# A new table of lengths for the planner that orders all engines, and two biases added by one-row products instead of on GpSimd

## The chip, the cores and the metric

One core of one Trainium2 chip runs the whole program. The metric is the device time of one execution in microseconds (us). PE is TensorE, DVE is VectorE, ACT is ScalarE, POOL is GpSimd, SP is SyncE, which here only issues DMAs. A difference of about 0.5% (31 us) is what a measurement of this kernel can tell from no change.

## The reference

Four graph layers on 50000 nodes of 256 features, each added to its input and normalised over the features:

```python
edge_index = jnp.stack([src, dst])        # 12500 random edges, their reverses, 50000 loops
x = _layernorm(x + _L0_gnn_ref(x, edge_index, W1, b1, W2, b2, a))          # two mean-of-means products, PReLU
x = _layernorm(x + _L1_gnn_ref(x, src, dst, W_s, b_s, W_r, b_r, a_w, a_b)) # attention, 8 heads of 32
x = _layernorm(x + _L2_gnn_ref(x, edge_index, W, att_src, att_dst, bias, Wp, bp))  # attention, then a product
x = _layernorm(x + _L3_gnn_ref(x, edge_index, W, att_src, att_dst, bias))  # attention, ReLU, division by the norm
```

All arithmetic is float32. In layer 1 the message of an edge is `sent_proj[senders]` with `sent_proj = nodes @ W_s + b_s`; the weights of the messages of a node sum to one, so `b_s` comes out once in every row. In layer 2 the row is `(agg + bias) @ Wp + bp`, whose constant part is `bias @ Wp + bp`.

## The kernel before

The edges make two kinds of rows. Nodes with no random edge need only matrix products: they are 49 **dense** tiles of 512 rows (`nd`), and each goes through all four layers by itself. The other rows are 50 **linked** tiles of 512 slots (`ng`, K = 4 chunks of 128), and go through seven **passes**: passes 0 to 2 and the first part of 3 are the hops of layer 0, passes 3, 4 and 5 end with the tables of the next layer, passes 4, 5 and 6 are the attentions of layers 1, 2 and 3. A pass starts when the one before has stored its tables. Inside a pass a running row is handed from chunk to chunk: in passes 0 to 3 PE writes a chunk's sums (line 1059), ACT copies one row of them (line 1316), and PE goes on; in passes 4 to 6 PE writes (line 1168), DVE multiplies the row into the next chunk (lines 2032 to 2035), and PE goes on.

The order of work on every engine is fixed when the program is built. `schedule` and `dense_parts` give a `Plan` some ten thousand parts, each with its engine, its length in us, the parts it needs, and a rank. Linked parts have the rank of their tile; dense parts have a rank above a million, so they fill what is left. `Plan.run` plays a list schedule with these lengths, and the order in which parts start is the order in which each engine's instructions are written. At run time nothing is reordered: an instruction whose semaphore is late holds up all behind it on its engine. Six of the eight PSUM banks are a ring that all products share, filled and emptied in that order.

Names that matter: `half_product` (line 974) makes one half of a tile's product with a 256-wide weight, `ws` for the messages and `wr` for the receivers in pass 3. `wp0`, `wp1` (line 1178) are the last product of layer 2 in pass 5. `xb` (line 2419) is an addition on POOL over a whole tile, in pass 3 of `bs_c`, the bias of layer 1, and in pass 4 of `bc`, the constant part of layer 2. It stands between a tile's normalisation, whose result is already turned for the next products, and the store of the tile as the next pass's residual (`xst`).

```python
# in schedule: a hop of the carried row, and the addition of a bias
put(("T", f"hop{k}", q), 0.6 if p < 3 else 1.1, into + behind)
put(("G", "xb", q), 2.5, here("Ttp0", "Ttp1"))
```

Of the kernel before, what the change touches and what calls it, by code (L numbers as in the profile page):

```python
# [6 lines left out]
P = 128  # L7
# [46 lines left out]
class Plan:  # L54
# [3 lines left out]
    HOP = 0.12  # L58
# [10 lines left out]
    def run(self):  # L69
# [38 lines left out]
        while left:  # L108
# [15 lines left out]
            end[x] = s + length + landing  # L124
# [13 lines left out]
def dense_parts(plan, nd):  # L138
# [14 lines left out]
    for t in range(-1, nd + 5):  # L153
        add(("V", "sums", t), 0.8, [("S", "sq21", t - 2), ("V", "bq1", t - 2), ("V", "ratio", t - 1), ("S", "sq3", t - 3), ("S", "sqn", t - 4), ("S", "squ", t - 5), ("S", "root", t - 2),
                                    ("V", "t31", t - 4), ("V", "hd1", t - 5), ("V", "ratio", t - 2), ready])
        add(("S", "root", t), 0.5, [("V", "sums", t), ("V", "mo", t - 1)])
        add(("V", "ratio", t), 1.0, [("S", "root", t), ("V", "ud", t - 6), ("V", "mo", t - 1), ("S", "ln", t - 7)])
        add(("V", "mo", t), 0.8, [("V", "bny1", t), ("V", "ratio", t), ("V", "ta1", t - 2)])
    for d in range(nd):
        add(("G", "xin", d), 5.2, [spots, ("T", "x0", d - 2), ("T", "x1", d - 2)], landing=2.5)  # L160
        for c in range(2):
            add(("T", "x", d), 0.6, [("G", "xin", d), ready], h=c, bank="ring", emptied=[("S", f"xt{c}", d)])
            add(("S", "xt", d), 0.58, [("T", f"x{c}", d), ("T", "w21", d - 2), ("V", "yb", d - 2)], h=c)
            add(("T", "w1", d), 1.85, [("S", "xt0", d), ("S", "xt1", d)], h=c, bank="ring", emptied=[("S", f"rx{c}", d), ("V", f"h{c}", d)])
            add(("S", "rx", d), 0.68, [("T", f"w1{c}", d), ("V", "yb", d - 2)], h=c)
            add(("V", "h", d), 0.75, [("S", f"rx{c}", d)], h=c)
            add(("T", "w2", d), 1.85, [("V", "h0", d), ("V", "h1", d)], h=c, bank="ring", emptied=[("V", f"ux{c}", d)])
            add(("V", "ux", d), 0.75, [("T", f"w2{c}", d), ("T", "l11", d - 2), ("T", "l21", d - 2), ("T", "y1r1", d - 2)], h=c)
            add(("S", "nr", d), 0.75, [("V", f"ux{c}", d), ("T", "w21", d)], h=c)
            add(("T", "y1r", d), 0.6, [("V", "yb", d)], h=c, bank="ring", emptied=[("V", f"bny{c}", d)])  # L170
            add(("V", "bny", d), 0.8, [("T", f"y1r{c}", d), ("V", "mo", d - 1)], h=c)
# [30 lines left out]
def schedule(nd, ng, raw):  # L202
# [72 lines left out]
    for p in range(7):  # L275
# [9 lines left out]
        for i in range(ng):  # L285
# [2377 lines left out]
```

## Time and profile before

| what | us |
|---|---|
| median of 3 runs (6196.66 to 6226.3) | 6215.0 |
| profiled execution, own time | 6183.49 |
| profiled execution, span | 6181.1 |
| PE busy in the span | 4421.3 (72%) |
| DVE busy | 3879.9 (63%) |
| POOL busy | 3400.3 (55%) |
| ACT busy | 3049.0 (49%) |

The profiled execution is 31.5 us (0.5%) under the median of the runs. No engine is busy all the time, and the shares are means over passes with different limits, so the profile is read pass by pass: setup to 198 us, pass 0 to 842, pass 1 to 1740, pass 2 to 2350, pass 3 to 3392, pass 4 to 4460, pass 5 to 5352, pass 6 to the end.

### The profile page before, as it was taken

The numbers are of one execution on the slowest core, as the hardware profiler recorded it, in microseconds if no ns is written. First come the engines' busy times: TensorE is split into PE (matmuls) and PEld (weight loads), VectorE is DVE, ScalarE is ACT, GpSimd is POOL, SyncE is SP. The second block draws the span as 40 slices with busy tenths as digits, with TensorE's granted clock in tenths as the row PEclk, the third lists the DMA queues.
The fourth block names the chain that finished last, engine by engine and source line by source line (L and its number), as shares of the span: only waits on it lengthen the run. The fifth ranks groups of instructions, "written<-read, shape, count | busy, mean of one in ns | idle before, by whom it ended". The sixth has DMA issues, their size and how long they took to land. (4 is left out here: it accounts for less than half of the span.)

```text
span 6181.1 us, 78807 instructions
## 1 busy us (share of the span) xinstructions
PE 4421.3 (72%) x19370; PEld 3218.1 (52%) x19370; DVE 3879.9 (63%) x10667; ACT 3049.0 (49%) x8955; POOL 3400.3 (55%) x2982
## 2 busy tenths in 40 slices
PE   0334336768988778888888889888878988655554
PEld 0111113435655556667766666666667777543333
DVE  8422112224556557778877687877777777578786
ACT  0122223334567676666665455555545545355555
POOL 1566764553346556666664565666543333276775
PEclk9555558889999899999999888888889999655555
DMA  1466632223345454545443454444334444344443
GB/s 37 159 232 221 204 106 95 96 92 117 110 137 181 155 169 169 179 174 178 171 167 121 147 167 155 161 156 160 120 120 151 151 150 143 118 149 147 149 149 100
DMA packets 360218, 905.76 MB, mean 147 GB/s; under 512 B 69943, under 2 KB 144159, under 8 KB 359770
## 3 DMA queue, kind: packets, MB, share of 16 engines
q1 hardware_dynamic: 249578, 626.47, 29.0%
q0 software_dynamic: 110192, 274.25, 14.7%
q8 instruction: 166, 2.72, 0.2%
q14 instruction: 282, 2.31, 0.1%
HBM read 565.74 MB, written 340.13 MB: 147 GB/s over the span
## 5 line engine op out<-in xcount | busy, mean ns | idle before, releaser
L1059 PE MATMUL psum<-got,sf 128*128 128x256 f32 x1600 | 640.6, 489 | 686.9 <-issue 404.6
L2310 POOL DMA_INDIRECT got<-hop,end_i x600 | 632.9, 1055 | 697.5 <-PE psum L1059 436.8
L2310 POOL DMA_INDIRECT got<-tab,end_i x600 | 683.0, 1138 | 388.8 <-PE psum L1168 219.7
L1059 PEld LDWEIGHTS psum<-got,sf 128*128 128x128 f32 x1600 | 320.8, 229 | 964.8 <-issue 733.6
L1168 PE MATMUL psum<-got,sf 128*128 128x264 f32 (+2 forms) x1200 | 480.1, 491 | 384.3 <-DVE got L2035 282.2
L1316 ACT COPY got<-psum 1x256 f32<-1x256 f32 x796 | 281.2, 353 | 612.6 <-remote 258.4
L1168 PEld LDWEIGHTS psum<-got,sf 128*128 128x128 f32 x1200 | 240.2, 242 | 504.5 <-DVE got L2035 333.2
L1961 DVE TENSOR_TENSOR res<-psum,own 128x512 f32<-128x512 f32 x300 | 206.5, 688 | 430.9 <-remote 129.2
L1302 ACT CAST sf<-s 128x512 f32<-128x512 uint8 x350 | 214.9, 615 | 506.3 <-DVE s L1950 215.8
L1206 ACT ACTIVATE squares<-res,l_sv 128x256 f32<-128x256 f32 x600 | 297.2, 496 | 245.4 <-DVE l_sv L1936 203.6
L1354 ACT ACTIVATE res<-res,l_mo 128x256 f32<-128x256 f32 x600 | 310.6, 588 | 128.3 <-DVE l_mo L1924 128.0
L1194 ACT COPY xl_t<-psum 128x512 f32<-128x512 f32 x400 | 217.8, 584 | 249.6 <-remote 126.5
L1320 ACT ACTIVATE res<-res,invc 128x256 f32<-128x256 f32 x600 | 270.9, 498 | 123.7 <-DVE res L1961 67.6
L987 PE MATMUL psum<-xl_t,w 128*128 128x512 f32 x400 | 209.5, 672 | 122.8 <-ACT xl_t L1194 97.9
L965 PE MATMUL psum<-ident,res 128*128 128x128 f32 x1600 | 237.1, 296 | 82.1 <-ACT res L1354 34.9
L2338 POOL DMA_INDIRECT out<-hd,didx x196 | 205.4, 1048 | 134.9 <-ACT hd L1267 78.7
L2390 POOL TENSOR_TENSOR l_mo<-l_mo,power 128x4 f32<-128x4 f32 x150 | 169.9, 1133 | 198.6 <-DVE l_mo L1992 196.9
L2423 POOL DMA_INDIRECT out<-res,out_i x200 | 207.1, 1036 | 124.2 <-ACT res L1354 68.1
L2310 POOL DMA_INDIRECT x_in<-in_x,didx x196 | 204.8, 1045 | 124.0 <-PE psum L965 65.5
L965 PEld LDWEIGHTS psum<-ident,res 128*128 128x128 f32 x1600 | 198.1, 152 | 142.7 <-ACT res L1354 46.6
L2310 POOL DMA_INDIRECT own<-in_x,own_i x200 | 202.8, 1014 | 124.7 <-issue 67.1
L2310 POOL DMA_INDIRECT got<-in_x,src_i x200 | 203.5, 1017 | 61.5 <-issue 59.4
(508 smaller groups left out, 12946.2 us busy)
## 6 DMA issues: line engine op xcount, KB each, us to landing
own<-hop SPq DMA_DIRECT2D x150, 512.0 KB
x_t<-res SPq DMA_DIRECT2D x150, 512.0 KB
xo<-x_t SPq DMA_DIRECT2D x150, 512.0 KB
hop<-res SPq DMA_DIRECT2D x100, 512.0 KB
tab<-tab SPq DMA_DIRECT2D x50, 536.0 KB
own<-tab SPq DMA_DIRECT2D x50, 536.0 KB
r_t<-rec_b SPq DMA_DIRECT2D x50, 528.0 KB
rec_b<-r_t SPq DMA_DIRECT2D x50, 528.0 KB
```

The costliest lines, as they stand in the source:

```text
L965: i = T.transpose(o[:, k * P:(k + 1) * P], src[:, k, c * P:(c + 1) * P], ident[:])
L987: i = T.matmul(o, w1[:, c, f * P:(f + 1) * P], rows_t[:, c, :], start=(c == 0), stop=(c == 1))
L1059: T.matmul(o, sf_of(q)[:, k * P:(k + 1) * P], got_of(q)[:, k * FEAT:(k + 1) * FEAT], start=(p < 3), stop=True).then_inc(at("l_agg"), 1)
L1168: T.matmul(bank(3 + k % 2)[:, 0:g.ext], sf_[:, k * P:(k + 1) * P], got_of(q)[:, k * g.width:k * g.width + g.ext], start=True, stop=True).t ...
L1194: S.copy(dst, filled_bank(eng, name, q)[:, 0:dst.shape[1]]).then_inc(at("s_out"), 1)
L1206: i = S.activation(squares[:, k, :], src[:, k, :], ACT.Square, bias=bias, scale=scale, accum_out=acc[:, k:k + 1])
L1302: S.copy(sf_of(q), s8_of(q)[:, 0:ROWS]).then_inc(at("l_sf"), 1)
L1316: S.copy(got_of(to)[0:1, c * FEAT:(c + 1) * FEAT], bank(3 + h // 2)[0:1, (h % 2) * FEAT:(h % 2 + 1) * FEAT]).then_inc(at("l_carry"), 1)
L1320: m = S.mul(res_of(q)[:, k, :], res_of(q)[:, k, :], invc[:, k, i:i + 1])
L1354: m = S.activation(res_of(q)[:, k, :], res_of(q)[:, k, :], ACT.Identity, bias=l_mo[:, par, 7, k:k + 1], scale=l_mo[:, par, 6, k:k + 1])
L2310: eng.indirect_dma_start(out=dst, out_offset=None, in_=table, in_offset=bass.IndirectOffsetOnAxis(ap=idx, axis=0), bounds_check=rows_ - 1, ...
L2423: eng.indirect_dma_start(out=out, out_offset=bass.IndirectOffsetOnAxis(ap=out_i[:, k, i:i + 1], axis=0), in_=res_of(q)[:, k, :], in_offset ...
```

## The change

Three things change. Most lengths in the planner's table become shorter, a few longer. A result's delay gets its own table (`LAG`): it no longer keeps the engine, only the part that needs the result. And `xb` is gone: `b_s` enters the message table as a product of a row of ones with the bias row ahead of the two real products, and `bc` enters the product of pass 5 the same way, so no bias is left to add afterwards and `xst` waits for the normalisation alone.

```diff
-    HOP = 0.12
+    HOP = 0.05
+    LAG = {"T": 0.16, "S": 0.1, "V": 0.08, "G": 0.0, "Y": 0.0}
...
-            end[x] = s + length + landing
+            end[x] = s + length + landing + self.LAG[e]
...
-            add(("T", "w2", d), 1.85, [("V", "h0", d), ("V", "h1", d)], h=c, bank="ring", emptied=[("V", f"ux{c}", d)])
+            add(("T", "w2", d), 1.73, [("V", "h0", d), ("V", "h1", d)], h=c, bank="ring", emptied=[("V", f"ux{c}", d)])
...
-                if p < 5:
-                    put(("G", "xb", q), 2.5, here("Ttp0", "Ttp1"))
-                put(("Y", "xst", q), 0.35, here("Snorm" if p == 5 else "Gxb"), landing=3.0)
+                put(("Y", "xst", q), 0.35, here("Snorm"), landing=3.0)
...
-                    put(("T", f"agg{k}", q), 0.6, here("Vlead" if k == 0 else f"Vagg{k - 1}", "Ssel") + bank_)
-                    put(("V", f"agg{k}", q), 0.78 if p != 5 else 0.5, here(f"Tagg{k}", me))
+                    put(("T", f"agg{k}", q), {4: 0.46, 5: 0.3, 6: 1.03}[p], here("Vlead" if k == 0 else f"Vagg{k - 1}", "Ssel") + bank_)
+                    put(("V", f"agg{k}", q), {4: 0.75, 5: 0.4, 6: 0.68}[p], here(f"Tagg{k}", me))
...
-        def half_product(eng, name, q, h, rows_t, w, width=FEAT):
+        def half_product(eng, name, q, h, rows_t, w, width=FEAT, bias=None):
...
+                if bias is not None:
+                    T.matmul(here, one_row[:], bias[0:1, :], start=True, stop=False)
                 for c in range(2):
-                    i = T.matmul(here, rows_t[:, c, k * P:(k + 1) * P], w[:, c, :], start=(c == 0), stop=(c == 1))
+                    i = T.matmul(here, rows_t[:, c, k * P:(k + 1) * P], w[:, c, :], start=(c == 0 and bias is None), stop=(c == 1))
...
-                    m = T.matmul(here, zt[:, k * P:(k + 1) * P], wp[:], start=True, stop=True)
+                    T.matmul(here, one_row[:], bc[0:1, :], start=True, stop=False)
+                    m = T.matmul(here, zt[:, k * P:(k + 1) * P], wp[:], start=False, stop=True)
...
-            elif name == "xb":
...
-                G.tensor_tensor(res_of(q), res_of(q), over((bs_c if p == 3 else bc)[:], K), ALU.add).then_inc(at("l_xb"), 1)
...
-                    eng.wait_ge(at("l_xb"), q - stop_a + 1)
+                    eng.wait_ge(at("l_ln"), ln_of(q) + 1)
```

Each linked tile gets 4 one-row products in pass 3 and 4 in pass 5, 400 in all; 100 POOL additions go. Some setup tensors also change places, without work in the passes.

The order that comes out differs on every engine. On PE in pass 3, before, between two hops of the carried row (`psum<-own,ident` and `psum<-got,sf`; `ws,xl_t` and `wr,xl_t` are the tables' products, `h_t,w` the second product of a dense tile, `x_in` its first transposes):

```order
L1056 MATMUL psum<-own,ident 128x256
L1059 MATMUL psum<-got,sf 128x256
L974 MATMUL psum<-ws,xl_t 128x256 x4
L974 MATMUL psum<-wr,xl_t 128x256 x4
L974 MATMUL psum<-ws,xl_t 128x256 x4
L974 MATMUL psum<-wr,xl_t 128x256 x4
L1056 MATMUL psum<-own,ident 128x256
L1059 MATMUL psum<-got,sf 128x256
L1008 MATMUL psum<-h_t,w 128x512 x2
```

At a like place in the change on PE (`bs,one_row` is the one-row product):

```order
L1059 MATMUL psum<-own,ident 128x256
L1062 MATMUL psum<-got,sf 128x256
L975 MATMUL psum<-bs,one_row 128x256
L977 MATMUL psum<-ws,xl_t 128x256 x2
L975 MATMUL psum<-bs,one_row 128x256
L977 MATMUL psum<-ws,xl_t 128x256 x2
L977 MATMUL psum<-wr,xl_t 128x256 x4
L975 MATMUL psum<-bs,one_row 128x256
L977 MATMUL psum<-ws,xl_t 128x256 x2
L975 MATMUL psum<-bs,one_row 128x256
L977 MATMUL psum<-ws,xl_t 128x256 x2
L977 MATMUL psum<-wr,xl_t 128x256 x4
```

The four products of a tile's tables still stand in one block between two hops, with four one-row products inside it.

On PE in pass 5, before, a stretch of one linked tile (`got,sf` is the carried chain, `fm,sm` and `own,sm` spread the attention terms, `wp,lgt` is the last product of layer 2):

```order
L1159 MATMUL psum<-fm,sm 128x4 x4
L1168 MATMUL psum<-got,sf 128x132
L1133 MATMUL psum<-own,sm 128x8 x4
L1168 MATMUL psum<-got,sf 128x132
L1008 MATMUL psum<-h_t,w 128x512 x2
L965 MATMUL psum<-ident,z 128x128 x4
L1008 MATMUL psum<-h_t,w 128x512 x2
L965 MATMUL psum<-ident,res 128x128 x8
L1178 MATMUL psum<-wp,lgt 128x256 x4
```

And in the change, from the last rows of pass 4 into pass 5 (`w,t3t` is the last product of a dense tile, `t2w,xl_t` the table product of pass 4):

```order
L977 MATMUL psum<-t2w,xl_t 128x136 x8
L977 MATMUL psum<-w,t3t 128x256 x8
L1136 MATMUL psum<-own,sm 128x8 x8
L1142 MATMUL psum<-ident,dm 4x128 x4
L1148 MATMUL psum<-ident,fmax 128x4 x4
L1162 MATMUL psum<-fm,sm 128x4 x4
L1142 MATMUL psum<-ident,dm 4x128 x4
L1171 MATMUL psum<-got,sf 128x132
```

That `w,t3t` row is the last dense product of the program: pass 5 has no dense rows left on PE. Counted by the two halves of a dense tile's second product (`h_t,w`) among the carried rows of the passes, the order of before has 6, 17, 14, 7 and 5 dense tiles in passes 1 to 5, and that of the change 4, 20.5, 17, 7.5 and 0 (the mean of the two halves). In neither has pass 6 any.

On POOL in pass 4, before, two linked tiles (`got` are the gathers, `l_mo` the power for the normalisation, `own,pp` the tile's own weighting, `res,bc` the addition `xb`):

```order
L2310 DMA got<-tab,end_i 128x256 x4
L2390 TENSOR_TENSOR l_mo<-l_mo,power 128x4
L2413 TENSOR_TENSOR own<-own,pp 128x4x256
L2414 COPY own<-pp 128x4x8
L2419 TENSOR_TENSOR res<-res,bc 128x1024
L2310 DMA got<-tab,end_i 128x256 x4
```

and in the change:

```order
L2394 TENSOR_TENSOR l_mo<-l_mo,power 128x4
L2417 TENSOR_TENSOR own<-own,pp 128x4x256
L2418 COPY own<-pp 128x4x8
L2314 DMA got<-tab,end_i 128x256 x4
L2394 TENSOR_TENSOR l_mo<-l_mo,power 128x4
```

The tile's large addition no longer stands between its weighting and the next gathers.

## Rows read from the trace of the kernel before

**Rows 1.** The page's first line.

```profile
span 6181.1 us, 78807 instructions
```

**Rows 2.** Stretches (passes 1b to 6): length, busy time by engine, granted clock, DMA.

```profile
core 0: us, PE busy (x) PEld busy (x) DVE busy (x) ACT busy (x) POOL busy (x), PEclk, DMA share, GB/s
...
1390.00:1740.00 350.00, 323.43 (x1313) 224.66 (x1314) 170.79 (x385) 184.58 (x475) 108.48 (x109) 0.98 0.32 107
1740.00:2350.00 610.00, 488.86 (x1947) 342.66 (x1946) 346.03 (x987) 430.61 (x1379) 345.87 (x340) 0.93 0.50 165
2350.00:3392.00 1042.00, 895.43 (x3913) 707.33 (x3912) 823.74 (x1747) 638.76 (x1793) 639.76 (x451) 0.94 0.48 168
3392.00:4460.00 1068.00, 924.37 (x4993) 698.82 (x4992) 830.67 (x2403) 562.13 (x1576) 641.17 (x459) 0.86 0.45 151
4460.00:5352.00 892.00, 760.68 (x4056) 621.82 (x4054) 653.99 (x2313) 446.23 (x1368) 334.54 (x313) 0.90 0.42 141
5352.00:6181.00 829.00, 445.34 (x1600) 308.52 (x1600) 621.79 (x1900) 436.71 (x1550) 547.34 (x503) 0.52 0.43 138
```

**Rows 3.** Last step of dense tiles: ns least/median/most, first and last start.

```profile
L1267 ACT ACTIVATE hd<-hd,d_sh,d_r x196: 583/586/630, 1698.0 to 5286.8; 128x256 f32<-128x256 f32 x196
```

**Rows 4.** PE groups of dense tiles, the costliest and the cheapest of eight.

```profile
L1008 PE MATMUL psum<-h_t,w 128*128 128x512 f32 x392 | 203.5, 648 | 4.3 <-issue 3.8 <-DVE h_t L1790 0.6
L1015 PE MATMUL psum<-ident,y1t 128*128 128x128 f32 x392 | 57.7, 280 | 1.6 <-DVE y1t L1805 1.6
```

**Rows 5.** PE in order of time in pass 3: start, us, instructions.

```profile
3014.06 1.89 PE L974 MATMUL psum<-ws,xl_t 128*128 128x256 f32 x8
3015.79 1.89 PE L974 MATMUL psum<-wr,xl_t 128*128 128x256 f32 x8
```

**Rows 6.** PE products of 128 and of 8 rows, 16 columns: busy us, mean ns.

```profile
L1156 PE MATMUL psum<-rec_b,sm 128*128 128x16 f32 x400 | 80.9, 278 | 1.3 <-DVE rec_b L2118 1.1
L1157 PE MATMUL psum<-ident,lgt 8*128 8x16 f32 x400 | 83.4, 282 | 0.0
```

**Rows 7.** POOL's operations on whole tiles: busy us, mean ns, idle before.

```profile
L2419 POOL TENSOR_TENSOR res<-res,bs_c 128x1024 f32<-128x1024 f32 x50 | 128.8, 2576 | 73.5 <-PE psum L965 68.6 <-ACT res L1354 4.5
L2419 POOL TENSOR_TENSOR res<-res,bc 128x1024 f32<-128x1024 f32 x50 | 126.1, 2523 | 128.2 <-PE psum L965 128.1
L2407 POOL TENSOR_TENSOR z<-z,aw 128x1024 f32<-128x1024 f32 x34 | 83.4, 2452 | 65.3 <-DVE z L2012 65.1
L2413 POOL TENSOR_TENSOR own<-own,pp 128x1024 f32<-128x1024 f32 x50 | 113.4, 2269 | 93.8 <-ACT pp L1390 93.7
```

**Rows 8.** POOL and DVE in order of time, at one place in pass 4.

```profile
3582.84 2.35 POOL L2419 TENSOR_TENSOR res<-res,bc 128x1024 f32<-128x1024 f32 x1
3582.97 3.31 DVE L2099 TENSOR_TENSOR_SCAN fmax<-opn,fmax,lgt 8x512 f32<-8x512 f32 x1
```

**Rows 9.** DVE groups in passes 3 and 4: busy us, mean ns.

```profile
L1933 DVE SCALAR_TENSOR_TENSOR res<-res,xo 128x256 f32<-128x256 f32 x400 | 212.3, 585 | 3.4
L2150 DVE TENSOR_TENSOR got<-got,pp 128x1024 f32<-128x1024 f32 x50 | 91.4, 1827 | 12.4 <-ACT pp L1390 12.4
L2151 DVE COPY got<-pp 128x32 f32<-128x32 f32 x50 | 48.8, 976 | 0.0
```

**Rows 10.** The same lines: ns least/median/most, first and last start.

```profile
L2099 DVE TENSOR_TENSOR_SCAN fmax<-opn,fmax,lgt x49: 1271/1272/3307, 3447.7 to 4405.7; 8x512 f32<-8x512 f32 x49
L1933 DVE SCALAR_TENSOR_TENSOR res<-res,xo x400: 412/420/5473, 2384.3 to 4443.6; 128x256 f32<-128x256 f32 x134
L2150 DVE TENSOR_TENSOR got<-got,pp x50: 1195/1914/2718, 3444.1 to 4420.5; 128x1024 f32<-128x1024 f32 x50
L2151 DVE COPY got<-pp x50: 161/182/2362, 3445.3 to 4421.7; 128x32 f32<-128x32 f32 x50
```

**Rows 11.** PE's waits in pass 6.

```profile
PE psum L1168 <- DVE got L2035: 259.1, 67, 7.0
```

**Rows 12.** A PE product of the carried chain of pass 6.

```profile
L1168 PE MATMUL psum<-got,sf 128*128 128x260 f32 x400 | 236.5, 693 | 266.8 <-DVE got L2035 261.7 <-issue 5.1
```

More of the change, by code:

```diff
@@ L161, in dense_parts @@
         for c in range(2):
[L162 to L166, printed above, removed]
@@ L315, in schedule @@
             b = ring("sf", q)
-            put(("S", "sel", q), 0.61, ready + prior("Ssel") + gone(b, {x: [chunk[x]] for x in range(7)}))
+            put(("S", "sel", q), 0.52, ready + prior("Ssel") + gone(b, {x: [chunk[x]] for x in range(7)}))
             if p >= 3:
@@ L335, in schedule @@
                     if p < 3:
-                        put(("V", f"sum{h}", q), 0.69, held[h] + here("Gown" if p == 0 else "Yown") + room)
-                        put(("S", f"mean{h}", q), 0.8, here(f"Vsum{h}"))
+                        put(("V", f"sum{h}", q), 0.61, held[h] + here("Gown" if p == 0 else "Yown") + room)
+                        put(("S", f"mean{h}", q), 0.81, here(f"Vsum{h}"))
                     else:
-                        put(("V", f"x1a{h}", q), 0.96, held[h] + here("Yxo") + room)
+                        put(("V", f"x1a{h}", q), 0.79, held[h] + here("Yxo") + room)
             means = here("Smean0", "Smean1")
@@ L363, in schedule @@
-                put(("G", "rs", q), 1.05, here("Vsv") + [("S", "norm", q - 2)] * (i >= 2))
-                put(("V", "sh", q), 0.2, here("Grs"))
-                put(("S", "norm", q), 2.1, here("Vsh"))
+                put(("S", "sqv", q), 1.98, total + [("V", "sv", q - 2)] * (i >= 2))
+                put(("V", "sv", q), 0.07, here("Ssqv") + [("V", "sh", q - 2)] * (i >= 2))
+                put(("G", "rs", q), 1.28, here("Vsv") + [("S", "norm", q - 2)] * (i >= 2))
+                put(("V", "sh", q), 0.07, here("Grs"))
@@ L684, in build_program @@
             zeros = tb("zeros", [lanes, half * P])
-            (seg, src_r, raw_r, last_r, inv_r, open_r, other_r, total_r, host_r, own_r, out_r, want_r) = (
-                tb(f"row_{t}", [lanes, half, P]) for t in ("seg", "src", "raw", "last", "inv", "open", "other", "total", "host", "own", "out", "want"))
+            (seg, src_r, raw_r, last_r, inv_r, open_r, other_r, total_r, host_r, own_r) = (
+                tb(f"row_{t}", [lanes, half, P]) for t in ("seg", "src", "raw", "last", "inv", "open", "other", "total", "host", "own"))
             def reused(t, s):
@@ L1457, in vector_prep @@
             V.memset(awb[:], 0.0)
-            V.tensor_tensor(br[:], br[:], bs_raw[:], ALU.add)
             done(V.memset(t3b[:], 0.0))
```

193 lines of the change are left out of this document (99 added, 94 removed).

## The prediction

> **What bounds the kernel now.** I read the table of stretches first, one row for each pass [rows 2]. The reader is to see three things in it. From 1390 us to 5352 us PE is busy 323.43/350 = 92%, 488.86/610 = 80%, 895.43/1042 = 86%, 924.37/1068 = 87% and 760.68/892 = 85% of the time, at a granted clock of 0.86 to 0.98; no other engine is busier in any of these stretches, though in passes 3 and 4 DVE follows with 79% and 78%. In pass 6 PE is at 54% and at a clock of 0.52, the lower of its two levels, and DVE leads with 621.79/829 = 75%. POOL has its highest share of these in pass 6 (66%), and in passes 3 and 4 about 60%. Second, the last step of the dense tiles: the last starts at 5286.8 us [rows 3], so the filler runs out where pass 6 begins, and pass 6 is carried chain alone. Third, the waits: in pass 6 PE waits 259.1 us for the row that DVE hands on [rows 11]. So passes 2 to 5 are limited by PE with DVE close behind, and what PE does not use there, 610 + 1042 + 1068 + 892 - 3069.34 = 543 us, is the room that a better order has.
>
> **Dense tiles moved.** One dense tile costs PE 23.8 us: eight groups from 57.7 to 203.5 us [rows 4] that add up to 1168 us, over 49 tiles. By the counts in the section on the change, pass 1 loses 2 tiles, pass 2 gains 3.5, pass 3 gains 3, pass 4 gains 0.5, and pass 5 loses its 5. At each pass's present share of PE (for pass 1 that of its second part) that is -2 x 23.8/0.92 = -52, +3.5 x 23.8/0.80 = +104, +3 x 23.8/0.86 = +83, +14, and -5 x 23.8/0.85 = -140 us: +9 us together. Moving the filler earlier is worth nothing by itself. The dense gathers and stores on POOL move with the tiles, in passes where POOL is idle 40% of the time; what they are queued ahead of is the next tile's gather, which runs a tile or more ahead.
>
> **One-row products.** Passes 3 and 5 get 200 each. No row has one row against 256 columns. The nearest is the same product with 128 rows: eight instructions for four products start 3015.79 - 3014.06 = 1.73 us ahead of the next block [rows 5], 0.216 us an instruction and two instructions a product, 0.43 us. That few rows make it shorter is not seen: with 8 rows a product takes 282 ns, with 128 rows 278 ns [rows 6]. So 200 x 0.43 = 86 us of PE in each of the two passes. The lower end is 0: PE has 147 us idle in pass 3 and 131 us in pass 5, and a one-row product that falls there costs nothing. The upper end is 86/0.86 + 86/0.85 = 201 us, idle time growing in proportion. I take the plain 172 us, since these products stand in blocks of PE work and not in the gaps. The new table's own 2.16 and 1.30 allow half of that; I go by the rows.
>
> **The addition on POOL goes.** It is 128.8 + 126.1 = 254.9 us on POOL [rows 7], and nothing is queued there that PE or DVE waits long for; freeing POOL alone I cost at nothing, and SP's earlier store too (the slot it frees is three tiles away, and nothing but the end of the pass waits for it). What it does to DVE is in the rows. At 3582.84 us the addition starts, at 3582.97 us DVE's scan, which takes 3.31 us in place of its median of 1.27 [rows 8, 10]. Taken over passes 3 and 4: the mean of the row additions is 585 ns against a median of 420, 400 times (66 us); the weighting 1827 against a least of 1195, 50 times (32 us); the copy behind it 976 against a median of 182, 50 times (40 us); that is 138 us by which DVE's operations are stretched [rows 9, 10]. Of POOL's whole-tile operations shown, the removed one is 254.9 of 451.7 us [rows 7], so I give it 56% of the stretch: 78 us. DVE is at 79% there and hands PE the carried rows, so I take all 78 us as a gain; the bounds are 0 (it lies in DVE's idle time) and 138 us (all of it was this addition's).
>
> **The order.** The old lengths are longer than the rows on PE: 1.85 us in the table for four products that take 1.73 [rows 5], 7%. A plan that fills PE with such lengths leaves 7% of it empty when it runs: 0.07 x 3612 us of passes 2 to 5 are 253 us. I take half, 125 us, because waits that no table foresees stay (gathers, the stretched operations of POOL that remain, the clock). The lower end is 0, the upper 253. In pass 6 the old table has 0.6 us for a product that takes 693 ns [rows 12], so the order there is made for a faster chain than the real one, and DVE is idle 829 - 622 = 207 us of it. I take a fifth, 40 us; between 0 and 100. Its order keeps the same parts, so no more.
>
> **The sum.** +9 + 172 - 78 - 125 - 40 = -62 us against the profiled execution's span of 6181.1 us [rows 1] (own time 6183.49): about 6120 us. The median of the runs is 31.5 us above that execution, so on medians 6215 - 62 = 6153, say 6150 us. By pass I expect pass 2 to grow to 660 to 700 us and pass 3 to 1080 to 1160 us, pass 4 to shrink to 990 to 1050 us, pass 5 to 780 to 840 us and pass 6 to about 790 us.
>
> **The rivals.**
> *PE becomes the bound of pass 3 (slower).* Pass 3 gets 71 us of dense work and 86 us of one-row products: 895 + 71 + 86 = 1052 us of PE work in a pass that lasts 1042 us now. If the order gains nothing and PE's share stays at 86%, pass 3 lasts 1223 us; with the price at 201 us and nothing but the stretch gained, +9 + 201 - 78 = +132, with no stretch gained +210: 6347 to 6425 us. For it speaks that PE is already the busiest engine there; against it that its idle time has a cause which the change removes in part. It decides when pass 3 lasts more than 1200 us.
> *Pass 5 loses its clock.* Without dense tiles PE has 761 - 5 x 23.8 + 86 = 728 us of work there, at a clock of 0.90. Pass 6, which has no dense tiles either, runs at 0.52. Should pass 5 be granted 0.70, the work becomes 936 us and the pass 130 us longer than I expect: 6280 us. Against it: from 2350 us to 4460 us the clock held at 0.86 and above at a like PE share.
> *The addition held DVE for longer than its share.* If all of the 138 us of stretch were its own, and the rest as in the forecast, +9 + 172 - 138 - 165 = -122: 6093 us. For it: its means of 2576 and 2523 ns are the longest of POOL's whole-tile operations [rows 7]; against it: DVE's weighting and copy lie beside POOL's own weighting too.
> The Trainium skill, "SBUF — State Buffer", section "Who interferes with whom", has it that a DVE operation with two inputs from SBUF and a GpSimd operation that reads SBUF exclude each other for a whole instruction, whichever came second. By that each of the 100 additions could hold DVE for its full 2.35 us, an estimate of 235 us, and the total would be 5996 us. The stretched scan agrees with it in kind.
> *Gains and costs cancel.* The order gives half of what I take (62 + 20 us): +9 + 172 - 78 - 82 = +21, 6236 us.
> *The order closes most of the gaps.* All of the 253 us and 100 us of pass 6: +9 + 172 - 78 - 353 = -250, 5965 us. For it: the room is 543 us. Against it: many of the waits are of the chain itself.
>
> **How the numbers follow.** My forecast gets 0.36, the order that closes most 0.12, the longer hold 0.07, cancelling 0.17, the PE bound 0.20, the clock 0.08. A measurement here tells 0.5%, 31 us, from no change. Faster by more (below 6184 us): 0.12, 0.07 and most of the 0.36, 0.50. Within 0.5%: the cancelling case and the edges of its neighbours, 0.21. Slower: the PE bound, the clock, and what is left of the cancelling case, 0.29. The range leaves out the worse half of the PE bound and the best of the closing order: 5970 to 6340 us. The forecast's own is 6090 to 6184 us.
>
> **What would show it.** Right: no whole-tile addition on POOL, the row additions of passes 3 and 4 back at a mean near 420 to 500 ns, the one-row products at two instructions of about 0.216 us each, dense work over by the end of pass 4, pass 5 shorter, PE's share in pass 3 at 90% or more. Wrong: pass 3 beyond 1200 us, pass 5 not shorter or at a lower clock, pass 6 unchanged at 829 us, or DVE still stretched, by the POOL operations that stay.

## The result, and the profile after

The changed kernel takes 6446.0 us (median of 8 runs, 6443.15 to 6453.98), the kernel before 6213.2 us beside it (8 runs): a ratio of 1.0376, with a 95% interval of 1.0358 to 1.0395. It is 3.8% slower, 233 us. The forecast was 6150 us, and 6446 us lies beyond its range too.

The first line of the changed kernel's page, and its stretches (passes 2 to 6, with the columns of [rows 2]). Here and below each pass begins as far ahead of its first gather as in [rows 2]; pass 4, for one, 11 us ahead of the first gather from its table, which starts at 3403 us before and at 3568 us here:

```profile
span 6435.7 us, 80163 instructions
```

```profile
1655.00:2327.00 672.00, 553.45 (x2191) 396.55 (x2190) 385.74 (x1117) 472.13 (x1526) 369.84 (x360) 0.91 0.47 153
2327.00:3557.00 1230.00, 1125.32 (x4648) 803.32 (x4647) 817.40 (x1939) 700.77 (x1977) 544.75 (x432) 0.95 0.42 146
3557.00:4588.00 1031.00, 961.89 (x5234) 740.02 (x5232) 834.24 (x2574) 608.85 (x1760) 525.41 (x418) 0.88 0.48 158
4588.00:5624.00 1036.00, 932.74 (x3816) 673.10 (x3816) 543.72 (x1924) 336.48 (x956) 284.65 (x266) 0.74 0.34 114
5624.00:6435.00 811.00, 440.55 (x1600) 307.33 (x1600) 627.08 (x1900) 439.55 (x1550) 563.64 (x503) 0.52 0.43 141
```

Beside [rows 2] the reader is to see that pass 1 ends 85 us earlier, and that passes 3 and 5, the two that got one-row products, are longer by 188 and 144 us. In pass 5 PE is busy 932.74/1036 = 90% of the time, with fewer instructions than before (3816 against 4056) and at a granted clock of 0.74 where it was 0.90. Its busy time grew while its instructions went down, so the instructions themselves became longer, or stand further apart.

Where, the order of time shows. PE in pass 3, one half of the message table (start, us, what, instructions), and under it the weight loads (PEld) of the same place, with the idle time ahead of them in brackets:

```profile
2901.99 0.69 PE L975 MATMUL psum<-bs,one_row 1*128 1x256 f32 x2
2902.61 1.13 PE L977 MATMUL psum<-ws,xl_t 128*128 128x256 f32 x4
2903.67 0.69 PE L975 MATMUL psum<-bs,one_row 1*128 1x256 f32 x2
2904.30 1.13 PE L977 MATMUL psum<-ws,xl_t 128*128 128x256 f32 x4
2905.26 1.89 PE L977 MATMUL psum<-wr,xl_t 128*128 128x256 f32 x8
```

```profile
2899.95 1.70 PEld L977 LDWEIGHTS psum<-wr,xl_t 128*128 128x128 f32 x8
2901.99 0.29 PEld L975 LDWEIGHTS psum<-bs,one_row 1*128 1x128 f32 x2 [0.33 <-issue]
2902.61 0.73 PEld L977 LDWEIGHTS psum<-ws,xl_t 128*128 128x128 f32 x4 [0.33 <-issue]
2903.67 0.29 PEld L975 LDWEIGHTS psum<-bs,one_row 1*128 1x128 f32 x2 [0.33 <-issue]
```

Starts are what counts here, not durations, since products overlap. The half lasts 2905.26 - 2901.99 = 3.27 us; without the two one-row products it took 1.73 [rows 5]. A one-row product has its two instructions in 2902.61 - 2901.99 = 0.62 us, 0.31 each in place of 0.216. The `ws` products behind it pay too: four instructions in 1.06 us, where 0.87 would do. The second fence says why: the load of a `bs,one_row` product starts in the same instant as the product (2901.99), and so does that of the `ws` product behind it (2902.61); loads between products of 128 rows run ahead (the eight of `wr` start at 2899.95, 0.22 us before their products).

In the last product of layer 2, in pass 5, every other product has one row, and this is PE there, the first half at the high level of the clock (granted 0.96), and right behind it, after a fall at 5116.25 us, at the low one (0.50):

```profile
5113.93 0.69 PE L1181 MATMUL psum<-bc,one_row 1*128 1x256 f32 x2 [0.73 <-issue]
5114.56 0.70 PE L1182 MATMUL psum<-wp,lgt 128*128 128x256 f32 x2
...
5116.43 0.64 PE L1171 MATMUL psum<-got,sf 128*128 128x132 f32 x2
5117.01 1.22 PE L1181 MATMUL psum<-bc,one_row 1*128 1x256 f32 x2
5118.15 1.22 PE L1182 MATMUL psum<-wp,lgt 128*128 128x256 f32 x2
...
5121.47 0.65 PE L1171 MATMUL psum<-got,sf 128*128 128x132 f32 x2
```

The half takes 2.50 us (5113.93 to 5116.43), then 4.46 us (5117.01 to 5121.47). Eight instructions at 0.216 us are 1.73 us.

The other steps, in rows that answer to [rows 3], [rows 7], [rows 9, 10] and [rows 11]:

```profile
L1271 ACT ACTIVATE hd<-hd,d_sh,d_r x196: 583/586/627, 1703.5 to 4625.3; 128x256 f32<-128x256 f32 x196
L2417 POOL TENSOR_TENSOR own<-own,pp 128x1024 f32<-128x1024 f32 x50 | 123.8, 2476 | 153.2 <-ACT pp L1394 153.0
L1937 DVE SCALAR_TENSOR_TENSOR res<-res,xo 128x256 f32<-128x256 f32 x400 | 189.2, 528 | 3.4
L2154 DVE TENSOR_TENSOR got<-got,pp 128x1024 f32<-128x1024 f32 x50 | 63.8, 1276 | 9.1 <-ACT pp L1394 8.8
L2155 DVE COPY got<-pp 128x32 f32<-128x32 f32 x50 | 49.9, 998 | 0.0
PE psum L1171 <- DVE got L2039: 235.2, 60, 8.6
```

The last step of dense work starts at 4625 us, 37 us into pass 5; before, it went on almost to the end of that pass. Of POOL's whole-tile operations the weighting of pass 4 (113.4 us in [rows 7], 123.8 here) and that of pass 3 are left; the addition is gone. DVE's row additions came down from 585 to 528 ns and the weighting from 1827 to 1276; the copy behind it did not (976, now 998). The wait of pass 6 is 235.2 us instead of 259.1.

### The profile page after: what moved, and what is told of

The parts are those of the page before. It is cut to its first block and busy times, and to the rows that moved or that the text cites. A ratio compares the mean times of both kernels' runs of the same rounds, so it can differ in the third digit from the quotient of the medians.

```text
span 6435.7 us, 80163 instructions
## 1 busy us (share of the span) xinstructions
PE 4868.6 (76%) x20170; PEld 3428.7 (53%) x20170; DVE 3776.3 (59%) x10667; ACT 3066.9 (48%) x8955; POOL 3166.5 (49%) x2882
## 5 line engine op out<-in xcount | busy, mean ns | idle before, releaser
L1062 PEld LDWEIGHTS psum<-got,sf 128*128 128x128 f32 x1600 | 324.4, 229 | 969.3 <-issue 770.6
L1171 PEld LDWEIGHTS psum<-got,sf 128*128 128x128 f32 x1200 | 262.7, 258 | 429.7 <-DVE got L2039 286.6
L1198 ACT COPY xl_t<-psum 128x512 f32<-128x512 f32 x400 | 230.8, 583 | 402.8 <-PE psum L966 247.5
L966 PE MATMUL psum<-ident,res 128*128 128x128 f32 x1600 | 286.3, 311 | 19.2 <-ACT res L1363 6.6
L2399 POOL TENSOR_TENSOR l_ss<-l_ss,power 128x4 f32<-128x4 f32 x50 | 59.1, 1183 | 479.7 <-DVE l_ss L2216 479.7
L983 PE MATMUL psum<-t3w,xl_t 128*128 128x268 f32 x800 | 269.6, 470 | 0.9 <-ACT xl_t L1198 0.8
L966 PEld LDWEIGHTS psum<-ident,res 128*128 128x128 f32 x1600 | 226.2, 162 | 82.1 <-issue 40.7
```

Of the source, the lines that this page charges most:

```text
L966: i = T.transpose(o[:, k * P:(k + 1) * P], src[:, k, c * P:(c + 1) * P], ident[:])
L983: m = T.matmul(o, rows_t[:, c, k * P:(k + 1) * P], w[:, c, :], start=(c == 0), stop=(c == 1))
L1062: T.matmul(o, sf_of(q)[:, k * P:(k + 1) * P], got_of(q)[:, k * FEAT:(k + 1) * FEAT], start=(p < 3), stop=True).then_inc(at("l_agg"), 1)
L1171: T.matmul(bank(3 + k % 2)[:, 0:g.ext], sf_[:, k * P:(k + 1) * P], got_of(q)[:, k * g.width:k * g.width + g.ext], start=True, stop=True).t ...
L1198: S.copy(dst, filled_bank(eng, name, q)[:, 0:dst.shape[1]]).then_inc(at("s_out"), 1)
```

## The experiments

Three explanations were put to the test. **Price theory:** a product whose weights fill fewer rows of PE than its neighbours' cannot have its load hidden, so one-row products cost far more than 0.43 us, and their neighbours pay with them. **Clock theory:** pass 5 got long because its dense tiles left and the clock fell. **Order theory:** the new order is worse in itself.

The runs were made in three groups of four, each beside the kernel before, whose medians were 6209.8, 6154.7 and 6140.8 us. So ratios are compared, and 1% is 62 us. The passes' lengths and clocks are from the profiled executions.

### The bias products from 128 rows

```diff
-        one_row = sb("one_row", [1, P])
+        one_row = sb("one_row", [P, P])
...
-            V.memset(one_row[:], 1.0)
+            V.memset(one_row[:], 1.0 / P)
...
-                    T.matmul(here, one_row[:], bias[0:1, :], start=True, stop=False)
+                    T.matmul(here, one_row[:], bias[:], start=True, stop=False)
...
-                    T.matmul(here, one_row[:], bc[0:1, :], start=True, stop=False)
+                    T.matmul(here, one_row[:], bc[:], start=True, stop=False)
```

> The changed kernel, with each bias product made from 128 rows (weights all 1/128, the bias repeated in all rows) in place of one row; the same products in the same order. Price theory (a one-row product costs more than its own two instructions, since the weight loads around it no longer run ahead): instructions at 0.216 us again, a half product of pass 3 at 2.6 us in place of 3.27, one of pass 5 at 1.73 in place of 2.50 at the high clock; 68 us of pass 3 and 77 to 100 us of pass 5 come back, about 6290 us. Clock theory (the dense tiles gone from pass 5 let the clock fall there): instructions change nothing of it, pass 5 stays near 950 us, 6350 us or more. Order theory (the new order itself is worse): 6446 us within 40.

Measured: 6154.1 us, ratio 0.9915 [0.9889, 0.9941], 0.85% faster than before and 0.0461 (286 us) under the changed kernel, by the same number of instructions in the same order; the price theory's 6290 us was 136 us too high. PE and its loads in pass 3, then passes 3 and 5:

```profile
2910.20 0.59 PE L975 MATMUL psum<-bs,one_row 128*128 128x256 f32 x2
2910.63 1.03 PE L977 MATMUL psum<-ws,xl_t 128*128 128x256 f32 x4
2911.50 0.59 PE L975 MATMUL psum<-bs,one_row 128*128 128x256 f32 x2
2911.93 1.03 PE L977 MATMUL psum<-ws,xl_t 128*128 128x256 f32 x4
2912.79 1.89 PE L977 MATMUL psum<-wr,xl_t 128*128 128x256 f32 x8
```

```profile
2909.99 0.41 PEld L975 LDWEIGHTS psum<-bs,one_row 128*128 128x128 f32 x2
2910.42 0.84 PEld L977 LDWEIGHTS psum<-ws,xl_t 128*128 128x128 f32 x4
```

```profile
2312.00:3455.00 1143.00, 1034.36 (x4645) 827.77 (x4644) 817.83 (x1935) 699.18 (x1975) 550.04 (x432) 0.96 0.45 157
4481.00:5326.00 845.00, 725.61 (x3816) 614.45 (x3816) 540.66 (x1922) 336.01 (x953) 281.16 (x266) 0.86 0.42 140
```

The half takes 2912.79 - 2910.20 = 2.59 us, and the loads start 0.21 us ahead of their products. Pass 3 gives back 87 us (68 expected) and pass 5 191 us, about twice what the starts at the high clock explain: there the clock came back too, from 0.74 to 0.86. The order theory falls, and the clock theory in its form ("instructions change nothing of it").

The Trainium skill, "TensorE: Matmul & The Clock Gate", section "Step-by-step: what each phase is for", says that the next loads are pulled ahead of running products if their row groups don't conflict or if they go to the background buffer, and that the number of rows doesn't matter for a load's time. The loads agree with the second: the median load of a `bs,one_row` product takes 184 ns from one row and 190 ns from 128. The price lay in when a load may start, and for that the rows did matter here: in the lines shown it starts 0.21 us ahead of its product with 128 rows, and not ahead at all from one row to 128.

### The parts of the change apart

The bias part alone: the planner of before with only the parts of `xb` taken out, and the changed kernel's program (the edit of the program is that of the section on the change).

```diff
-                if p < 5:
-                    put(("G", "xb", q), 2.5, here("Ttp0", "Ttp1"))
-                put(("Y", "xst", q), 0.35, here("Snorm" if p == 5 else "Gxb"), landing=3.0)
+                put(("Y", "xst", q), 0.35, here("Snorm"), landing=3.0)
```

> The order table of the kernel before (its lengths, its hop of 0.12, no delays), the whole-tile additions on POOL taken out, both biases through one-row products: the bias part of the change alone. Price theory: 172 us of plain products and about 150 us of lost overlap, less the 117 us by which DVE's operations are stretched less, so some 200 us slower than before, 6350 to 6430 us, pass 5 longer even with its dense tiles in it. Clock theory: pass 5 keeps five dense tiles and its clock of about 0.9, so most of the loss is gone: about 6270 us. Order theory: 6215 us or less.

Measured: 6462.2 us, ratio 1.0408 [1.0376, 1.0439], above the price theory's 6350 to 6430 us. Pass 5 keeps its dense tiles here and is the longest of all: 1127 us, PE busy 1025, at a clock of 0.75. So dense tiles don't hold the clock of this pass up, and it is low with one-row products, with dense tiles or without them.

The order part alone: the program of before, with the new planner and the parts of `xb` in it.

```diff
-                put(("Y", "xst", q), 0.35, here("Snorm"), landing=3.0)
+                if p < 5:
+                    put(("G", "xb", q), 2.5, here("Ttp0", "Ttp1"))
+                put(("Y", "xst", q), 0.35, here("Snorm" if p == 5 else "Gxb"), landing=3.0)
...
-                    put(("T", f"tab{k}", q), {3: 2.16, 4: 0.93, 5: 0.9}[p], ...
+                    put(("T", f"tab{k}", q), {3: 1.73, 4: 0.93, 5: 0.9}[p], ...
-                    put(("T", f"wp{h}", q), 1.3, ...
+                    put(("T", f"wp{h}", q), 0.87, ...
```

> The new order table, with the biases added on POOL as before (the table gets 1.73 and 0.87 us for the products that lose their bias, and the additions' parts back): the order part of the change alone. Price theory: the changed kernel less 172, less 150, plus the 117 us of stretch that come back: 6200 to 6260 us, pass 5 at 800 us with its clock low as in the changed kernel but less work. Clock theory: pass 5 stays above 900 us without its dense tiles, 6300 us or more. Order theory (the new order is worse in itself): 6350 us or more; if the order is worth what the prediction gave it, 6050 us.

Measured: 6090.2 us, ratio 0.9808 [0.9772, 0.9845]: the new order by itself is worth 1.9%, 119 us, more than the price theory gave it. Its passes 3 to 5:

```profile
2306.00:3386.00 1080.00, 952.47 (x4242) 756.47 (x4242) 876.89 (x1938) 692.72 (x1974) 667.04 (x481) 0.95 0.48 166
3386.00:4518.00 1132.00, 989.19 (x5238) 758.86 (x5237) 904.35 (x2574) 609.74 (x1756) 642.59 (x471) 0.86 0.43 144
4518.00:5272.00 754.00, 640.70 (x3416) 538.08 (x3416) 542.64 (x1924) 334.27 (x960) 276.09 (x265) 0.83 0.48 157
```

Pass 5 without dense tiles and without one-row products takes 754 us. Its clock is 0.83, a little under the 0.90 of before, but the pass is 138 us shorter, not longer.

The planner of before with products from 128 rows (both edits above) closes the square:

> The order table of the kernel before without the additions, with both biases through products from 128 rows. If order and price add up, the new order is worth 120 us here as it is with the additions (6210 to 6090), so 6154 + 120 = 6274 us. If the price alone decides and the new order is worth as little as with one-row products (6462 to 6446), 6462 - 292 = 6170 us. Clock theory: pass 5, which keeps its five dense tiles here, runs at 0.90 or more.

Measured: 6160.0 us, ratio 0.9997 [0.9974, 1.0021], that is 6208 us on the first group's scale, between the two forecasts. The new order is worth 1.9% with the additions, 0.8% with products of 128 rows, and 0.3% with one-row products, the last not clear of noise. It may be that an order gives back less the more PE has to do; no run shows it. Pass 5 has its dense tiles here, a clock of 0.86 and 958 us; 0.90 was expected by the clock theory.

### The whole price

The biases are left out altogether: neither `b_s` in the table of pass 3 nor the constant part in pass 5 is added.

```diff
-                    half_product(eng, name, q, h, rows_t, ws, bias=bs)
+                    half_product(eng, name, q, h, rows_t, ws)
...
-                    T.matmul(here, one_row[:], bc[0:1, :], start=True, stop=False)
-                    m = T.matmul(here, zt[:, k * P:(k + 1) * P], wp[:], start=False, stop=True)
+                    m = T.matmul(here, zt[:, k * P:(k + 1) * P], wp[:], start=True, stop=True)
```

> The changed kernel without the 400 one-row products and without the additions: the biases b_s of the third pass's table and b_p of the projection are left out. What it is faster than the changed kernel by is the whole price of the one-row products as they stand. Price theory: 322 us (172 plain and 150 of lost overlap), about 6125 us, pass 3 at 970 us and pass 5 at 800. If the products cost 0.43 us each and the rest is order or clock: 172 us, about 6275 us.

Measured: 5997.5 us, ratio 0.9659 [0.9629, 0.9688].

```profile
2311.00:3389.00 1078.00, 955.98 (x4246) 758.10 (x4245) 798.58 (x1936) 694.63 (x1975) 551.03 (x432) 0.95 0.48 166
3389.00:4420.00 1031.00, 962.26 (x5235) 740.13 (x5233) 832.93 (x2577) 609.17 (x1761) 520.78 (x418) 0.89 0.48 158
4420.00:5182.00 762.00, 638.16 (x3416) 529.92 (x3416) 536.15 (x1924) 336.40 (x954) 282.09 (x266) 0.85 0.46 156
```

Against it the one-row products cost 1.0376 - 0.9659 = 0.0717, 445 us, more than the 322 expected; products of 128 rows 0.0256, 159 us; and the additions on POOL (the run with the order alone) 0.0149, 93 us, all of it in pass 4 (1132 against 1031 us; in pass 3 2 us). The two kernels of the last difference were planned with slightly different lengths, so it holds a little of the order as well. Pass 3, expected at 970 us, takes 1078.

### How few rows are few, and what is paid for

```diff
-        one_row = sb("one_row", [1, P])
+        one_row = sb("one_row", [64, P])
...
-            V.memset(one_row[:], 1.0)
+            V.memset(one_row[:], 1.0 / 64)
...
-                    T.matmul(here, one_row[:], bias[0:1, :], start=True, stop=False)
+                    T.matmul(here, one_row[:], bias[0:64, :], start=True, stop=False)
...
```

> The changed kernel with 64 rows (weights 1/64) in place of one. If any count below 128 loses the overlap of the weight loads, as one row does, instructions start 0.30 to 0.32 us apart and the time is 6446 us within 30. If the price is one of very few rows, they start 0.216 us apart, 6154 us within 30. Something between says that the price grows with the rows missing.

Measured: 6400.7 us, ratio 1.0389 [1.0361, 1.0416], the same as with one row. PE in pass 3, and pass 5:

```profile
2910.21 0.70 PE L975 MATMUL psum<-bs,one_row 64*128 64x256 f32 x2
2910.83 1.13 PE L977 MATMUL psum<-ws,xl_t 128*128 128x256 f32 x4
...
2913.49 1.89 PE L977 MATMUL psum<-wr,xl_t 128*128 128x256 f32 x8
```

```profile
4546.00:5578.00 1032.00, 923.29 (x3816) 664.75 (x3816) 543.08 (x1924) 336.88 (x958) 285.34 (x266) 0.75 0.35 115
```

The half takes 3.28 us. Half of the rows are as bad as one.

One product of 512 columns for each bank, in place of two of 256:

```diff
-                if bias is not None:
-                    T.matmul(here, one_row[:], bias[0:1, :], start=True, stop=False)
+                if bias is not None and k % 2 == 0:
+                    T.matmul(o, one_row[:], bias[0:1, :].unsqueeze(1).to_broadcast([1, 2, FEAT]), start=True, stop=False)
...
```

> The changed kernel with one one-row product of 512 columns for each bank (the bias read twice) in place of two of 256: the same columns, half the instructions and half the changes between one row and 128. If the price sits at each instruction's weight load or at each change, half of the 292 us comes back, about 6300 us. If a one-row product streams slower by the column, 6446 us.

Measured: 6287.8 us, ratio 1.0194 [1.0161, 1.0227]. Of the 0.0461 between one row and 128 rows 0.0182 came back, 40%, where half was expected: the price goes with instructions and changes, not with columns. Pass 5's clock stays at 0.75.

Which of the two, the changed kernel's trace tells when it is read instruction by instruction: it goes with the changes. The two instructions of a one-row product are not alike. The second one's load starts 0.21 us ahead of it, as the loads between products of 128 rows do (medians 213 and 214 ns); only where the count of rows changes, from 128 to one or back, does a load start with its product (2 ns). The instruction ahead of such a change takes 0.30 to 0.31 us to the next start and the one behind it 0.32, in place of 0.216. So a change costs about 0.2 us at the high clock, and a one-row product among others has two. With 64 rows the figures are the same, and with 512 columns the extra at a change is the same 0.1 us on either side (0.52 and 0.53 us, where the instructions of 128 rows and 512 columns start 0.43 us apart).

Three bf16 pieces of each bias (their sum is the fp32 value) in a tile of 128 rows, one instruction in place of two:

```diff
-        one_row = sb("one_row", [1, P])
+        one_row = sb("one_row", [P, P], mybir.dt.bfloat16)
+        bs3 = sb("bs3", [P, FEAT], mybir.dt.bfloat16)
...
+            V.memset(one_row[:], 1.0 / 32)
...
+            def in_pieces(pieces, whole):
+                done(V.tensor_copy(pieces[:], whole[:]))
+                rest = whole
+                for parts in (((32, 64), (64, 128)), ((64, 128),)):
+                    for lo, hi in parts:
+                        done(V.tensor_tensor(att_tmp[lo:hi, :], rest[lo:hi, :], pieces[lo:hi, :], ALU.subtract))
+                        done(V.tensor_copy(pieces[lo:hi, :], att_tmp[lo:hi, :]))
+                    rest = att_tmp
+                done(V.memset(pieces[96:128, :], 0.0))
...
```

> The new order, each bias cut into three bf16 pieces that add up to it exactly, in rows 0 to 31, 32 to 63 and 64 to 95 (zeros below), times bf16 weights of 1/32 in 128 rows: one instruction a product in place of two. Products of 128 rows in fp32 cost 6154 - 5998 = 157 us for all 400; if the price goes with the time of the instructions, a quarter of that, about 40 us, so 6040 us. If a change of type beside fp32 products loses the overlap of the loads as one row does, 0.1 us each at 800 places, 6100 us or more.

Measured: 6032.1 us, ratio 0.9794 [0.9765, 0.9823]. PE in pass 3:

```profile
2930.45 0.27 PE L976 MATMUL psum<-bs,one_row 128*128 128x256 bf16 x1
2930.56 1.03 PE L978 MATMUL psum<-ws,xl_t 128*128 128x256 f32 x4
2931.43 0.27 PE L976 MATMUL psum<-bs,one_row 128*128 128x256 bf16 x1
```

The bias product takes 0.11 us, and the fp32 products behind it keep their 0.87: a change of type costs nothing here. Passes 3 and 5 take 1090 and 793 us, 12 and 31 more than without any bias: 43 us, near the 40 expected (by the ratios, which lie in different groups, 84). At 0.9794 it is not to be told from the order alone (0.9808).

### What lowers the clock of pass 5

To the kernel with products from 128 rows each of them is added a second time, at half the weight:

```diff
-            V.memset(one_row[:], 1.0 / P)
+            V.memset(one_row[:], 0.5 / P)
...
                     T.matmul(here, one_row[:], bias[:], start=True, stop=False)
+                    T.matmul(here, one_row[:], bias[:], start=False, stop=False)
...
                     T.matmul(here, one_row[:], bc[:], start=True, stop=False)
+                    T.matmul(here, one_row[:], bc[:], start=False, stop=False)
```

> The new order with every bias product from 128 rows done twice (weights of 1/256): as much time on PE in passes 3 and 5 as the one-row products took, but from full rows. The products cost 157 us once, so 314 us and a ratio of 1.015 to 1.018 if the price adds up. Pass 5: if its low clock in the changed kernel (0.74, against 0.86 with products of 128 rows) comes of how long PE works, it is 0.74 to 0.78 here too and the pass is near 900 us; if it comes of the few rows, 0.85 or more and near 850 us.

Measured: 6271.7 us, ratio 1.0229 [1.0180, 1.0279]. Pass 5:

```profile
4527.00:5445.00 918.00, 795.85 (x4216) 674.39 (x4216) 539.41 (x1922) 335.79 (x953) 281.66 (x266) 0.89 0.39 129
```

The second set of products cost 0.0314 by the ratios, which lie in different groups, where the first cost 0.0256; passes 3 and 5 together got 151 us longer by it, and 148 by the first. The clock is 0.89, with PE busy 87% of the pass. So 158 us more work on PE than without any bias (796 against 638) did not lower the clock. The four kernels with few-row products in pass 5 (one row in either order, 64 rows, 512 columns) lie at 0.74 to 0.75, and those with 128 rows or none at 0.83 to 0.89 with the new order, with the old one at 0.86. PE's share is 90 to 91% in the four and 84 to 87% in the others.

The traces show where the clock falls. In pass 5 of the changed kernel it goes from the high to the low level 33 times, 11 of them with a one-row product begun in the 3 us before; with 64 rows it is 10 of 34, with 512 columns 16 of 33, with one row in the old order 31 of 49. With fp32 products from 128 rows, once, twice and in the old order, it is none of 31, 27 and 39. And it stays low for longer: 536 us of the pass in the changed kernel, 232 with 128 rows. So falls right behind the bias products come only where these have few rows. Why was not settled, nor why pass 3, with as many of them, keeps 0.95.

### Few-row products that were there before

The logits of pass 4 come in by products of 8 rows, between products of 128 [rows 6]. The rows below are set to zero once, and all 128 are used:

```diff
-                        m = T.matmul(o[:, k * w:(k + 1) * w], lgt[0:g.heads, par, k * P:(k + 1) * P], ident[0:g.heads, 0:w], start=False, stop=True)
+                        m = T.matmul(o[:, k * w:(k + 1) * w], lgt[:, par, k * P:(k + 1) * P], ident[:, 0:w], start=False, stop=True)
```

In the kernel before, this edit alone:

> The kernel before, its order and additions as they are, with the 8-row logits made from 128 rows: the one edit alone. Price theory: the spread logits of pass 4 shorten by 40 to 75 us of PE work; pass 4 was held by PE (87%) and by DVE (78%) both, so 20 to 60 us of it, a ratio of 0.990 to 0.997. If few rows cost nothing beyond their instructions, 1.000.

Measured: 6112.0 us, ratio 0.9940 [0.9904, 0.9976], within the price theory's 0.990 to 0.997. Pass 4 is 1038 us instead of 1068.

On top of the bf16 pieces:

> The kernel with biases in bf16 pieces, and in pass 4 the 400 instructions that bring 8 rows of logits against an 8-row identity made from 128 rows (the rows below are set to zero once). They are few-row products that the kernel had before. If the price holds for these too, an alternating pair of products, which takes about 0.62 us a chunk now, takes 0.25 to 0.4, and 200 chunks give back 40 to 75 us of pass 4, where PE is 93% busy: a ratio near 0.970 where the bf16 kernel had 0.979. If pass 4 is held by DVE's chain, nothing: 0.979.

Measured: 6005.4 us, ratio 0.9774 [0.9730, 0.9818]. PE in pass 4, of the changed kernel, then of this one:

```profile
4013.94 0.39 PE L1160 MATMUL psum<-ident,lgt 8*128 8x16 f32 x2
4014.26 0.40 PE L1159 MATMUL psum<-rec_b,sm 128*128 128x16 f32 x2
```

```profile
3927.92 0.37 PE L1160 MATMUL psum<-rec_b,sm 128*128 128x16 f32 x2
3928.14 0.38 PE L1161 MATMUL psum<-ident,lgt 128*128 128x16 f32 x2
```

Starts of these products, of two instructions each, 0.32 us apart became 0.22. Against the kernel with bf16 pieces PE's busy time in pass 4 fell from 960 to 895 us and the pass from 1028 to 1002. In the ratio that is 0.2%, less than the 0.9% expected and not clear of noise: what else holds pass 4 took most of it.

With the table told the lengths of these products:

> The kernel before this one, with the order table told the lengths that its products now have (1.95 us for the half product with bias, 1.08 for the projection, 1.0 for the spread logits). If truer lengths help, some 20 to 40 us below the run before it in this list; if the order is no longer what limits, the same within 0.5%.

Measured: 6018.2 us, ratio 0.9801 [0.9759, 0.9843], no difference. Pass 3 fell from 1093 to 1031 us, pass 4 rose from 1002 to 1089.

| kernel | pass 3 | pass 4 | pass 5 | its clock | ratio |
|---|---|---|---|---|---|
| before | 1042 | 1068 | 892 | 0.90 | 1 |
| the change (one row) | 1230 | 1031 | 1036 | 0.74 | 1.0376 |
| 64 rows | 1227 | 1031 | 1032 | 0.75 | 1.0389 |
| one row, 512 columns | 1176 | 1030 | 967 | 0.75 | 1.0194 |
| 128 rows | 1143 | 1026 | 845 | 0.86 | 0.9915 |
| 128 rows, twice | 1221 | 1032 | 918 | 0.89 | 1.0229 |
| bf16 pieces | 1090 | 1028 | 793 | 0.83 | 0.9794 |
| bf16 pieces, logits from 128 rows | 1093 | 1002 | 790 | 0.84 | 0.9774 |
| additions on POOL, new order | 1080 | 1132 | 754 | 0.83 | 0.9808 |
| no bias | 1078 | 1031 | 762 | 0.85 | 0.9659 |
| old order, one row | 1140 | 997 | 1127 | 0.75 | 1.0408 |
| old order, 128 rows | 1057 | 993 | 958 | 0.86 | 0.9997 |
| before, logits from 128 rows | 1042 | 1038 | 882 | 0.92 | 0.9940 |
| bf16 pieces, logits, true lengths | 1031 | 1089 | 772 | 0.84 | 0.9801 |

## Why the prediction was wrong

**One-row products: the step that failed.** The prediction took 172 us and bounded it by 0 and 201. It was 445 us. What it took is near the price of products from 128 rows (159 us measured), and with those the kernel takes 6154 us, the forecast within 4 us; that it is so close is luck, since its other terms missed by 13 to 37 us, in both directions (below). "That few rows make it shorter is not seen" asked the wrong question of the mean durations in [rows 6], which are alike for 8 and for 128 rows. The starts of those same products, in the order of time, are 0.32 us apart, and 0.22 when all have 128 rows. The mean of one instruction does not hold the time in which it could not yet start. The upper end of the bound came from the same reading; the lower, that such products fall into idle time, fails too, as products from 128 rows already cost nearly all of their 172 us. Against the kernel without any bias the one-row products made pass 3 longer by 152 us and pass 5 by 274. In pass 3 the starts explain it: 3.27 - 1.73 = 1.54 us for each of 100 halves. In pass 5 they explain 163 us at the high clock (2.50 us, where four instructions at 0.216 take 0.87); the rest came with the fall of its clock from 0.85 to 0.74, which the sum did not hold.

**The order.** +9 - 125 - 40 = -156 us were forecast for the order with its moved tiles, -119 measured with the additions, so sign and size were about right. That the gain comes from lengths that are 7% too long is not shown: lengths, `HOP` and `LAG` were not changed one by one, and truer lengths gave nothing in the last run above. Pass 6, forecast at 790 us, takes 809 to 820 us in the kernels with the new order. Pass 4 did shrink to its forecast 990 to 1050 us (1031), though with more dense work than the forecast gave it: counted by carried rows, half a dense tile more fell to it, but in the stretch of pass 4 the dense products of line 1008 (now 1011) rise from 48 to 72, and a tile has 8 of them. Of the changed kernel, from 3557 to 4588 us (ns least/median/most, first and last start):

```profile
L1011 PE MATMUL psum<-h_t,w x72: 592/592/1222, 3557.2 to 4487.9; 128*128 128x512 f32 x72
```

Three tiles more at 23.8 us of PE are 71 us. With the additions kept, pass 4 takes 1132 us in the new order. What stands between the last carried row of one pass and the first of the next must be counted to the pass in whose time it runs.

**The addition on POOL.** 78 us forecast, 93 measured: right in kind, a little low, and pass 4 had all of it. DVE's busy time in passes 3 and 4 fell by 876.89 + 904.35 - 798.58 - 832.93 = 150 us, of which the total kept 93. That the size came so near is luck in part. The three operations whose stretch gave the 138 us gave back 26 of the 150: the row additions went from 556 to 507 ns, the weighting from 1503 to 1271, and the copy, which still lies beside POOL's own weighting, did not get shorter (904, then 998). The rest lies in other operations on DVE. What POOL's freed time and the earlier store add to the 93 us was not separated. The Trainium skill's rule in "SBUF — State Buffer", section "Who interferes with whom", gave an estimate of 235 us; the trace agrees that DVE is held, but with 150 us for 100 additions not for the full length of each.

**The rivals.** PE did become the bound of pass 3: 91% busy and 1230 us, beyond the 1200 at which this rival was to decide, and its 6347 to 6425 us came nearest. But it got there by other terms. It took the price at 201 us at most and the order as worth nothing; the price was 445 us, and the order gained 119. With products of 128 rows the pass takes 1143 us, with none 1078. Pass 5 did lose its clock, as that rival said (0.74, where it took 0.70), and was slower; but not since the dense tiles left: without them and with products of 128 rows it has 0.86, with them and with one-row products 0.75. Of the cause that this rival named little is left (0.83 to 0.89 without dense tiles and without few-row products, against 0.90 before), and its 6280 us holds no price above 172. The rival of the longer hold was right that DVE got back more than 78 us (150, where it took 138); the total kept less.

**The signs named ahead.** No whole-tile addition: right. Row additions at 420 to 500 ns: 528. One-row instructions at 0.216 us each: wrong, 0.31, and this sign alone decides the case. Dense work over by the end of pass 4: 37 us late. Pass 5 shorter: wrong. PE at 90% or more in pass 3: right. Of the signs of being wrong, pass 3 beyond 1200 us and pass 5 longer at a lower clock came; pass 6 did change, from 829 to 811 us.

## What to carry to other kernels

Where a product has few rows among products of 128, fill it up to 128 rows with zeros or with weights that add up to one: half the rows cost as much as one row, full ones let the loads run ahead. Where that can't be, let the count of rows change as seldom as possible: half the changes gave back 40% here. Cost an instruction on PE by the distance of starts in the order of time, next to the neighbours that it will have, never by its mean duration. And weigh a change of two parts by each part alone: here one of them gained 1.9% and the other lost 5.7%.

## What the hardware showed

Between fp32 products of 256 columns with 128 rows, instructions start 0.216 us apart at the high clock, and the load of the next runs 0.21 us ahead of it. Where the count of rows changes, from 128 to one or 64 or back, the load starts with its product instead; the instruction ahead of the change then takes 0.30 to 0.31 us to the next start and the one behind it 0.32, and at the low clock 0.56 and 0.59, where 128 rows alone take 0.43 (5117.01 to 5118.15 is 1.14 us for two). Between the two instructions of a one-row product the load runs ahead as between full ones. With 64 rows it is the same as with one (3.28 us for the half in place of 3.27); counts between 64 and 128 were not tried. In bf16 and from 128 rows such a product takes 0.11 us between fp32 products, without a cost to them. And pass 5's granted clock, a mean over stretches at the two levels, was 0.74 to 0.75 with one-row or 64-row products and 0.83 to 0.92 in all other kernels; the cause of that is open.
